# A transformer of two layers on one core: the last expert layer made sparse, with its routing inside the attention before it

### Which function is being tuned?

```python
router_logits = jnp.einsum('bsd,ed->bse', x, W_router) + b_router
router_weights = jax.nn.softmax(router_logits, axis=-1)
topk_w, topk_idx = jax.lax.top_k(router_weights, TOP_K)        # 2 of 8
router_weights = sparse.at[b_idx, s_idx, topk_idx].set(topk_w)
expert_out = jnp.einsum('bsd,eod->bseo', x, W_experts) + b_experts
return jnp.einsum('bseo,bse->bso', expert_out, router_weights)
```

### What does the change do?

Seven of the eight tiles (`SPARSE`) are multiplied only with the experts that their rows chose. Each row goes to its two experts: its normalised form (`xn2`, kept for all tiles) is scattered by GpSimd into a table in DRAM (`xs_d`, 1024 places for each expert and a spare part) that was cleared before. The place of a row is counted by a small bfloat16 product (`positions_in_experts`). Behind the attention a table of 21 blocks of 128 places is made (`block_table`: 14 full blocks' worth of rows and up to seven part-filled); TensorE and SyncE load from it, into registers, each block's weights address and first row. Each block is loaded, turned, multiplied with its one expert (`one_block`), copied (`take_block`) and stored (`y_d`); when all are stored, GpSimd gathers each row's two results, 14 gathers, and VectorE adds them (`combine`). The last tile stays dense (`whole`): two of its experts come before the blocks, six behind. The biases of eight tiles are eight products of 32 rows.

The routing of a tile (normalise, turn, router's product, choice, positions, places) is done while the rotary attention works on the next tile. That stage's loop becomes written-out code on TensorE. The mean and root of each tile are taken in the cross attention (`measure`), so that the attention's own layernorm is one operation (`layernorm_measured`). In the cross attention one of the four row tiles of the next scores moves between the transposes. SyncE clears the table, one eighth per tile, and loads nine small tables ahead of `av1`.

```diff
+SPARSE = TILES - 1
+PLACES = B * S
+BLOCKS1 = SPARSE * P * TOPK1 // P + EXPERTS1 - 1
+SPARE = (EXPERTS1 - 1) * P
+ROWS1 = 9 * PLACES
+FIRST1 = 2
+AHEAD = 4
...
+        def turn_rows(pe, c, i):
+            c.xn2.add()
+            wait(pe, s_xn2, c.xn2.value())
+            for part in range(2):
+                pe_transpose(pe, c, [xn2[:, i * D + (part * 2 + j) * P:i * D + (part * 2 + j + 1) * P] for j in range(2)])
+            return c.tp.value()
+
+        def choice_logits(pe, c, turned):
+            wait(pe, s_tp_free, turned)
+
+            def emit(to):
+                for j in range(KD):
+                    done = nc.tensor.matmul(to[:, 0:EXPERTS1], xn2T[:, j * P:(j + 1) * P],
+                                            router1[:, j * EXPERTS1:(j + 1) * EXPERTS1], start=(j == 0), stop=(j == KD - 1))
+                return done
+            pe_project(pe, c, emit)
+
+        def positions_in_experts(pe, c):
+            c.sel1.add()
+            wait(pe, s_sel1, c.sel1.value())
+
+            def emit(to):
+                nc.tensor.matmul(to[:, 0:EXPERTS1], tri1, selb1, start=True, stop=False)
+                return nc.tensor.matmul(to[:, 0:EXPERTS1], ones1, cumb1, start=False, stop=True)
...
+            def tile(rest=False, turn=True, route=None):
                 queries_keys()
+                if route is not None:
+                    turned_rows = turn_rows(pe, c, route)
                 values()
                 if rest:
                     rest_values()
-                turned = second()
+                turned = second(turned_rows=None if route is None else turned_rows)
                 if rest:
                     turn_rest()
...
+            if st.rope:
+                tile()
+                pe.wait_ge(s_w["tables1"], 16 * TABLES1)
...
+            if st.rope:
+                for i in range(TILES - 3):
+                    tile(route=i)
+                tile(turn=False, route=TILES - 3)
+                turned_rows = turn_rows(pe, c, TILES - 2)
+                values()
+                choice_logits(pe, c, turned_rows)
+                project_out()
+                positions_in_experts(pe, c)
+                return
...
-                    turn_weights()
+                    turn_weights(lambda: scores(b + 1, range(0, 1)))
                     turned = c.tp.value()
-                    scores(b + 1)
+                    scores(b + 1, range(1, 4))
                     mix(b, turned)
-                turn_weights()
+                turn_weights(lambda: None if final else pe_turn_xn(pe, c, 1))
                 turned = c.tp.value()
...
+            def turn_block(k):
+                pe.wait_ge(s_xg1[k % AHEAD], 16 * (k // AHEAD + 1))
+                pe_transpose(pe, c, [xgk[k % AHEAD][:, j * P:(j + 1) * P] for j in range(KD)])
+                return c.tp.value()
+
+            def one_block(k, turned):
+                wait(pe, s_tp_free, turned)
+
+                def emit(to):
+                    for j in range(KD):
+                        done = nc.tensor.matmul(to, xgkT[k % 2][:, j * P:(j + 1) * P], wexp1[:, bass.ds(where[k] + j * D, D)],
+                                                start=(j == 0), stop=(j == KD - 1))
+                    return done
...
+            c.sel1.add()
+            wait(pe, s_sel1, c.sel1.value())
+            pe_project(pe, c, count_chosen)
+            turned = turn_rows(pe, c, TILES - 1)
+            choice_logits(pe, c, turned)
             pe.wait_ge(s_w["experts1"], 16 * EXPERTS1)
...
+            for e in range(FIRST1):
+                whole(e)
+            pe.wait_ge(s_table, 1)
+            registers = [pe.alloc_register(f"block_expert_{k}") for k in range(BLOCKS1)]
+            pe.load(registers, wfrom[0:1, :])
+            where = [pe.snap(r, min_val=0, max_val=(EXPERTS1 - 1) * W1) for r in registers]
+            turned = turn_block(0)
+            for k in range(BLOCKS1):
+                if k + 1 < BLOCKS1:
+                    following = turn_block(k + 1)
+                one_block(k, turned)
+                turned = following
+                if k == 0:
+                    pe.wait_ge(s_wmat, 1)
...
+        def measure(dve, i):
+
+            dve.drain()
+            nc.vector.bn_stats(stats, x[:, bass.ds(i * D, D)])
...
+            inverse_roots(dve, var, half, root, step)
+            nc.vector.tensor_copy(root1[:, bass.ds(i, 1)], root)
...
+        def choose_experts(dve, c, i):
+            c.route.add()
+            wait(dve, s_exp, c.route.value())
+            nc.vector.reciprocal(rinv, rsum)
+            dve.drain()
+            nc.vector.tensor_scalar(prob1, prob1, rinv, None, ALU.mult)
+            dve.drain()
+            nc.vector.max(ranked1, prob1)
+            dve.drain()
+            nc.vector.max_index(chosen1.bitcast(U32), ranked1, prob1)
+            nc.vector.tensor_copy(w12[:, bass.ds(i * TOPK1, TOPK1)], ranked1[:, 0:TOPK1])
+            dve.drain()
+            nc.vector.tensor_copy(pair1, chosen1.bitcast(U32)[:, 0:TOPK1])
+            dve.drain()
+            own = eqk[:, bass.ds(i * TOPK1 * EXPERTS1, TOPK1 * EXPERTS1)]
+            nc.vector.tensor_tensor(own.rearrange("p (r e) -> p r e", r=TOPK1), iota8.unsqueeze(1).broadcast_to([P, TOPK1, EXPERTS1]),
+                                    pair1.unsqueeze(2).broadcast_to([P, TOPK1, EXPERTS1]), ALU.is_equal)
+            dve.drain()
...
+        def take_places(dve, c, i):
+            dve_take(dve, c, lambda src: nc.vector.tensor_tensor(place1, src[:, 0:EXPERTS1], ebase, ALU.add))
+            done = nc.vector.tensor_tensor(cumb1, cumb1, selb1, ALU.add)
+            if isinstance(i, int) and i == SPARSE - 1:
+                done.then_inc(s_sel1, 1)
+            dve.drain()
+            own = eqk[:, bass.ds(i * TOPK1 * EXPERTS1, TOPK1 * EXPERTS1)]
+            nc.vector.tensor_tensor(both1.rearrange("p (r e) -> p r e", r=TOPK1), own.rearrange("p (r e) -> p r e", r=TOPK1),
+                                    place1.unsqueeze(1).broadcast_to([P, TOPK1, EXPERTS1]), ALU.mult)
+            dve.drain()
+            places = place_all[:, bass.ds(i * TOPK1, TOPK1)]
+            nc.vector.tensor_reduce(places, both1.rearrange("p (r e) -> p r e", r=TOPK1), AX.X, ALU.add)
+            dve.drain()
+            nc.vector.tensor_copy(slots1[:, bass.ds(i * TOPK1, TOPK1)], places).then_inc(s_place1, 1)
 
...
-                    layernorm(dve, i + 2 if not isinstance(i, int) else (i + 2) % TILES)
+                    if st.rope and (not isinstance(i, int) or i + 2 < TILES):
+                        layernorm_measured(dve, i + 2)
+                    else:
+                        layernorm(dve, i + 2 if not isinstance(i, int) else (i + 2) % TILES)
...
+                    if route is not None:
+                        choose_experts(dve, c, route)
...
+                    take_places(dve, c, route)
...
+                measure(dve, i)
...
+            block_table()
+            take_choice_logits(dve, c)
+            result_places()
+            choose_experts(dve, c, TILES - 1)
+            shares()
+            for e in range(FIRST1):
+                take_whole(e)
+            for k in range(BLOCKS1):
+                take_block(k)
+                if k in (2, 5):
+                    take_biases(k // 3)
+            done = 0
+            for e in range(FIRST1, EXPERTS1):
+                take_whole(e)
+                if e >= FIRST1 + 2:
+                    for i in range(2):
+                        if done < SPARSE:
+                            combine(done)
+                            done += 1
+            dve.drain()
+            nc.vector.tensor_copy(step, step).then_inc(s_whole, 1)
 
         def act_take(act, c, to, tanh=False, scale=None):
...
+            pool.wait_ge(s_cleared, 16 * TILES)
+            for i in range(SPARSE):
+                pool.wait_ge(s_place1, i + 1)
+                hold()
+                for r in range(TOPK1):
+                    n = i * TOPK1 + r
+                    pool.indirect_dma_start(xs_d, bass.IndirectOffsetOnAxis(ap=slots1[:, n:n + 1], axis=0),
+                                            xn2[:, i * D:(i + 1) * D], None).then_inc(s_scat1, 16)
+            for j in range(len(yk)):
+                pool.wait_ge(s_y1[j], 16 * len(range(j, BLOCKS1, len(yk))))
+            pool.wait_ge(s_yplace, 1)
+            hold()
+            for i in range(SPARSE):
+                for r in range(TOPK1):
+                    n = i * TOPK1 + r
+                    pool.indirect_dma_start(yg[n], None, y_d, bass.IndirectOffsetOnAxis(
+                        ap=yslots1[:, n:n + 1], axis=0)).then_inc(s_yg[i], 16)
...
+            def clear(i):
+                sp.dma_start(xs_d[bass.ds(i * (ROWS1 // TILES), ROWS1 // TILES), :].rearrange("(p r) d -> p r d", p=P),
+                             zeros.unsqueeze(1).broadcast_to([P, ROWS1 // TILES // P, D])).then_inc(s_cleared, 16)
...
+            load(router1, "router1", KD, s_w["tables1"])
```

(28 more changed lines are left out.)

335 lines of the change are left out of this document (241 added, 94 removed).

### What did one profiled run look like?

One profiled execution on the slowest core, in us unless ns is written; L12 is line 12 of the kernel. 1 busy time (PEld: TensorE's weight loads), 2 busy tenths in 40 slices (PEclk: granted clock), 3 DMA queues, 4 the chain that ended last, 5 costly groups with the idle time before them and its releaser, 6 DMA issues. The chain is left out here.

```text
span 2521.2 us, 48836 instructions
## 1 busy us (share of the span) xinstructions
PE 2324.2 (92%) x19338; PEld 1695.1 (67%) x19338; DVE 1116.2 (44%) x3030; ACT 321.9 (13%) x753; POOL 213.5 (8%) x266
## 2 busy tenths in 40 slices
PE   6999899997369999999979999999999999979999
PEld 5887688986258888888856766766766755544444
DVE  3666332333644444444334444444444436634333
ACT  0000011110001111111112222222222211100000
POOL 0000000000014333333310000000000000000000
PEclk8999899999579999999989999999999999989999
DMA  6224500002429999999951111111111132000000
GB/s 251 67 67 167 151 32 0 0 0 77 163 89 333 326 329 336 331 324 333 334 152 59 34 42 58 33 45 55 33 47 53 34 134 96 0 2 9 8 8 8
DMA packets 64677, 291.18 MB, mean 115 GB/s; under 512 B 9079, under 2 KB 9591, under 8 KB 55264
## 3 DMA queue, kind: packets, MB, share of 16 engines
q1 hardware_dynamic: 46976, 247.50, 27.1%
q0 software_dynamic: 16480, 40.62, 6.3%
...
HBM read 268.45 MB, written 23.13 MB: 116 GB/s over the span
## 5 line engine op out<-in xcount | busy, mean ns | idle before, releaser
L493 PEld LDWEIGHTS psum<-work,arena 128*128 128x128 f32 x3072 | 354.4, 193 | 31.7 <-issue 30.8
L493 PE MATMUL psum<-work,arena 128*128 128x128 f32 x3072 | 355.0, 276 | 1.4 <-ACT work L1282 1.4
L296 PEld LDWEIGHTS psum<-work,arena 128*128 128x128 f32 x2560 | 293.0, 194 | 8.7 <-issue 4.8
L296 PE MATMUL psum<-work,arena 128*128 128x128 f32 x2560 | 293.8, 277 | 3.0 <-ACT work L1223 1.7
L672 PE MATMUL psum<-arena,work 128*128 128x512 f32 x512 | 233.9, 620 | 0.0
L567 PE MATMUL psum<-work,arena 128*128 128x257 f32 x1024 | 229.6, 381 | 0.8 <-DVE arena L1084 0.8
L1223 ACT COPY work<-psum 128x512 f32<-128x512 f32 (+2 forms) x200 | 102.6, 540 | 985.9 <-PE psum L259 835.7
L588 PE MATMUL psum<-work 128*128 128x512 f32 x512 | 225.7, 594 | 2.9 <-ACT work L1223 2.2
L567 PEld LDWEIGHTS psum<-work,arena 128*128 128x128 f32 x1024 | 192.1, 190 | 29.4 <-issue 1.2
L302 PE MATMUL psum<-arena,work 128*128 128x512 f32 x448 | 199.7, 597 | 1.4 <-ACT work L1223 1.4
L672 PEld LDWEIGHTS psum<-arena,work 128*128 128x128 f32 x512 | 101.0, 199 | 126.5 <-issue 126.2
(11 more groups left out here) (174 smaller groups left out, 2217.6 us busy)
## 6 DMA issues: line engine op xcount, KB each, us to landing
arena<-in_experts SPq DMA_DIRECT2D x64, 2304.0 KB, 10.0
work<-in_ctxT SPq DMA_DIRECT2D x32, 514.0 KB, 4.3
...
arena<-in_experts SPq DMA_DIRECT2D x8, 1024.0 KB, 18.3
...
```

Source lines behind the costliest of these rows:

```text
L296: done = nc.tensor.matmul(to[:, n * P:(n + 1) * P], w[:, j, at:at + P], src[:, j * P:(j + 1) * P], start=(j == 0), stop=(j == KD - 1))
L493: done = nc.tensor.matmul(to[:, n * P:(n + 1) * P], w[:, at:at + P], xgT[e % 2][:, j * P:(j + 1) * P], start=(j == 0), stop=(j == KD - 1))
```

### How fast was the old version?

| | us |
|---|---|
| median of three runs | 2520.74 (2514.85 to 2523.68) |
| the profiled execution | 2523.09 |
| its span, first to last instruction | 2521.2 |
| TensorE busy | 2324.2 |
| VectorE busy | 1116.2 |
| ScalarE busy | 321.9 |
| GpSimd busy | 213.5 |

### What was predicted before the run?

TensorE's matmuls (busy 92% of the span) and its waits were taken to bound the kernel; -4.4 + 7.7 - 0.6 + 29.5 - 144.3 = -112.1 took 2523.1 us to 2411.0, as a median 2409, range 2386 to 2446.

### Faster or slower?

The kernel now needs 4.6% less time.

The changed kernel takes 2408.89 us (median of 4, 2405.59 to 2414.08); the kernel before, beside it on the same chip, 2522.21 (median of 4). The ratio is 0.9543, 95% interval 0.9513 to 0.9573. The prediction was 2409. The profiled execution took 2414.08 us, the longest of the four, with a span of 2412.3.

What follows compares the result with a forecast made beforehand.

Steps and rivals of the forecast that it cites:

- cross attention: Scores between the transposes save 24 waits of 0.24 us, fourth sequences cost +1.4, clearing nothing: -4.4 us (0 to -5.8).
- into the rotary stage: Later finished signal (4.2 us) and nine table loads (4.5) delay v's weights, less 1.0 slack: +7.7 us (+3 to +10).
- six routed tiles: Rotary stage: q waits for the second half's sum into x; tiles of 25.8 us, six 155.0 against 125.5: +29.5.
- clock term: Routed rotary tiles: the 3.6 us idle stretch before q slows the clock, 2.0 us per tile (0 to 2.9).
- Instruction supply: Rotary stage's written-out small products: 0 us for instruction waits, as both known stalls fell behind a loop's exit.
- Last scores to the last block: From the last scores' end (T): first block at T+40, 21 blocks of 3.93 us, last block ends at T+126.5.
- The end: Behind the last block: 14 gathers at 1.00 us each beside six experts, last sums and a store: 27.5 us.
- tiles that cost less: Rival, chance 0.12: rotary tiles keep their clock and v's weights come in time, -12 and -5: 2392 us.
- starved bursts: Rival, chance 0.13: 13 written-out rotary bursts wait 2.07 us each for instructions, about 35 us with clock: 2444.
- columns late: Rival, chance 0.07: in cross attention, clearing delays the columns, a 3 us stall in seven or eight tiles: 2432.
- gathers of 2.1 us: Rival, chance 0.06: at the end each gather takes 2.1 us instead of 1.0, +15: 2424 us.
- 8.87 us a burst: Rival, chance 0.03: each of 13 rotary bursts waits that long for instructions, 141 us with clock: slower, 2550.

Runs made afterwards that it cites:

- first experiment: The kernel before, with only TensorE's new order in the cross attention: 2516.01 us for 2524.79, ratio 0.9968.
- early-half run: The changed kernel with the second half's sum into x moved ahead of the softmax's second part in the rotary stage: 2419.97 us, ratio 0.9579.
- filled run: The changed kernel with six unused products of 256 columns ahead of q on routed tiles from the second on: 2406.71 us, ratio 0.9530.
- loop run: The changed kernel with TensorE's five middle routed tiles in a hardware loop, all routing the first tile's rows: 2411.24 us, ratio 0.9552.
- one-expert run: The changed kernel with one whole expert of the dense tile ahead of the blocks, not two: 2408.08 us, ratio 0.9548.

### Why was the prediction right, term by term?

That the number was right to 0.1 us is luck: the terms are off by 0.2 to 6.5 us, in both directions, and single executions of the changed kernel spread over 8.5 us. The bulk, the 140 products that fall away, stands in the last term, which was right to 4.4 us. With their predicted values first, in one profiled execution each:

| term | predicted | measured |
|---|---|---|
| cross attention | -4.4 | -10.9 |
| into the rotary stage | +7.7 | +11.0 |
| the unrouted tile | -0.6 | -0.8 |
| six routed tiles | +29.5 | +24.0 |
| last scores to the end | -144.3 | -139.9 |
| sum | -112.1 | -116.6 |

To this comes what no part of the change makes: x's rows were loaded 8.2 us later in this profiled execution than in that of before (1299.28 and 1291.04), the same program up to there; of that size is the spread between executions shown above. -116.6 + 8.2 is -108.4, and the spans differ by 108.9. The medians differ by 113.3.

- **Cross attention, mis-sized.** The first experiment gives 10.9 for 4.4. "24 times 0.24" was too small, a sequence got 0.45 shorter, and the +1.4 for the fourth sequences didn't come. The clearing is covered as taken, but "it is close" was wrong: it added the two landings (14.3 us), where the columns land 9.8 us behind their issue and leave 4.4 us. Doubled, the clearing costs 24 us.
- **Into the rotary stage, right with a missing piece.** The wait is 7.65 for 7.7, and its two causes are shown, at 4.27 us (signal) for 4.2 and 4.29 (tables) for 4.5. The close match is partly luck: it is the shortest of the eight waits of this kind (7.65 to 9.20), because v's weights land 5.5 us behind their issue here and up to 7.1 in the others. Missing was the clock: v takes 6.75 for 3.70 behind the wait. The prediction charged slow clock in the tiles and not here.
- **Routed tiles, mechanism right.** q starts at T+7.7 as worked out, and the early-half run, where q waits at most 0.69, shows that it waits for the second half's sum. The clock term, 2.0 a tile, is 1.8 to 3.2 on four tiles, by the filled run, and nothing on the first two routed ones (7.03 and 7.10). The first has no positions of a tile before it ahead of its q, and so no such wait. The second waits only 1.51 us: q starts at T+8.0 all the same, but behind the stall of 2.52 the turning and the output projection were slow (6.3 us for 3.9) and filled the rest. The prediction took six equal tiles of 25.8 where only four are so (25.2, 26.6, 25.2 and 26.4, together the 103.4 that four times its tile gives); the first two take 22.4 and 23.7, and that is the whole 5.5 us of this term.
- **Instruction supply, taken at 0.** The stage has one stall (2.52) and the way to the first block two (0.56, 1.56): 4.6 us and some clock, not 35. The kernel before had two on that way (2.07 and 2.83). The loop run shows that being written out costs nothing in the changed kernel. But the reason given, that only the code behind a loop's exit is hit, was wrong: the early-half run has six stalls above 1 us in straight code, and a shift of 128 instructions moves them. The Trainium skill ("Runtime: NRT & Kernel Launch", Instruction fetch mechanics) has it that sequential instructions stream in ahead; these stalls in straight code, read by their places as waits for instructions, say that this doesn't always keep up with 64 small products in 1.3 us.
- **Last scores to the last block, T+128.2 for T+126.5**, by errors that cancel. TensorE's way to the first block:

```profile
2266.64 1.11 PE L295 MATMUL psum<-ident,arena 128*128 128x128 f32 x4 [8.02 <-DVE arena L834]
...
2270.68 0.36 PE L416 MATMUL psum<-work 32*32 32x32 f32 x14 [1.56 <-issue]
2270.96 1.88 PE L323 MATMUL psum<-arena 128*128 128x8 f32 x8
2272.69 6.49 PE L429 MATMUL psum<-arena,work 128*128 128x256 f32 x16
...
2285.58 1.11 PE L295 MATMUL psum<-ident,arena 128*128 128x128 f32 x4 [5.56 <-DVE arena L834]
2287.16 1.88 PE L323 MATMUL psum<-arena 128*128 128x8 f32 x8 [0.46 <-ACT arena L1498]
2288.89 8.65 PE L749 MATMUL psum<-arena 128*128 128x512 f32 x16
...
2298.75 1.55 PE L764 MATMUL psum<-arena,work 128*128 x3 [0.33 <-ACT work L1498]
```

The rows are there at T+12.8 (13.5 predicted). But behind 8.02 us of waiting the router takes 1.88 for 1.05, the output projection 6.49 for 3.8 and a stall of 1.56 stands between; the two experts, behind 5.56, take 8.65 for 6.9. The register load, costed at 2.0 with 4.2 as the other figure, shows nowhere: the block waits 0.33 us, for ScalarE. First block at T+44.9 for T+40. The blocks take 3.87 each for 3.93, and the biases of four tiles 1.14 together, so they run side by side, 2.3 for 3.7: 83.3 for 86.5 in all.
- **The end, 30.2 for 27.5.** GpSimd's timeline of the gathers:

```profile
2387.11 0.96 POOL L1763 DMA_INDIRECT arena<-expert_results,small  x1 [0.30 <-issue]
2388.37 0.95 POOL L1763 DMA_INDIRECT arena<-expert_results,small  x1 [0.30 <-issue]
```

They come 1.25 us apart (0.95 and an issue gap of 0.30), not 1.00: the row of 1.00 in the earlier trace rows is the engine's time without the gap. The fourteen take 18.4 us (2385.82 to 2404.20) for 14.0. VectorE's timeline behind the last:

```profile
2403.53 3.25 DVE L1462 SCALAR_TENSOR_TENSOR x<-arena,small,x 128x512 f32<-128x512 f32 x4 [0.51 <-DMA arena<-expert_results,small]
2406.92 0.75 DVE L1443 SCALAR_TENSOR_TENSOR x<-psum,work,x 128x512 f32<-128x512 f32 x1
2407.58 1.57 DVE L1462 SCALAR_TENSOR_TENSOR x<-arena,small,x 128x512 f32<-128x512 f32 x2
2409.29 0.15 DVE L1486 COPY small<-small 128x1 f32<-128x1 f32 x1
```

The last expert is out of TensorE at 2402.7, but its sum into x waits behind four sums of gathered rows (3.25 us) and two more follow. Neither the gathers nor the experts set the end alone, as the one-expert run shows. By these rows it is the order of VectorE's sums behind both; no run changed that order, so this is not shown.

Of the rivals, tiles that cost less (0.12) came true for 5.5 of their 12 us and not for v's weights; starved bursts (0.13) are true in kind for neighbours of this kernel; and the others (columns late, gathers of 2.1 us, 8.87 us a burst) did not come.
